# Expert weights loaded and split tile by tile in descending order of expert size, routing counted chunk by chunk from raw rows

## The edit

In the first stage the tile counts are sorted, and the experts take their places ("slots") in descending order of tile count; the second stage uses the same order of experts, and every output copy on ScalarE looks up which expert a slot holds. Only slot 0's weights are loaded and split ahead of the tiles; for slot `j` the loads, the rounding on ScalarE, the subtraction on VectorE and the stores of low parts are placed among the eight tiles from `8 * (j - 1)` on. For this the tile loops of ScalarE and VectorE of the first stage are unrolled. GpSimd has no part in the splits any more. Logits of the first stage come from transposed raw rows and a gate weight whose column means are taken off; the reciprocal deviation is multiplied in later. ScalarE applies the norm instead of VectorE. Top-2 and counts are made chunk by chunk in the first stage, the counts by pairs of matmuls a row tile instead of a scan and three matmuls; the second stage makes them with the same 64 matmuls after its last logits. The gates are computed in the expert stage, after the first tile's rows are in. The copy of `x` to the DRAM rows that take the sums moves to the start.

```diff
@@ -246,100 +250,77 @@
...
+        MIN_TILES = L * TOPK // P // E
+
+        def load_up(q, j, e):
+            k = slice(j * DC, (j + 1) * DC)
+            q.dma_start(w11_raw[:, k, :], w11[bass.ds(e, 1)].rearrange("e (c p) i -> p (e c) i", p=P)).then_inc(w11_in, 16)
+            q.dma_start(w12_raw[:, k, :], w12[bass.ds(e, 1)].rearrange("e (c p) i -> p (e c) i", p=P)).then_inc(w12_in, 16)
+
+        def load_down(q, e):
+            for h in range(2):
+                q.dma_start(w2_stage[h].rearrange("p (c d) -> p c d", d=D),
+                            w2[bass.ds(e, 1)].rearrange("e (c p) d -> p (e c) d", p=P)[:, 2 * h:2 * h + 2, :]).then_inc(s_w2[h], 16)
+
+        def expert_of_slot(q, j):
+            return q.value_load(order[0:1, j:j + 1].bitcast(I32), min_val=0, max_val=E - 1)
...
+            def load_x(k):
+                sp.dma_start(x_all[:, k * G:(k + 1) * G, :], rows(x, k)).then_inc(x_all_in[k], 16)
+
...
-                for b in range(2):
-                    sp.wait_ge(x_in[b], j * 16 + 16)
-                    load_x(j * 2 + (b + 2), b)
+            for k in range(1, NCH):
+                load_x(k)
             sp.dma_start(pw_sb, pw.rearrange("(c p) d -> p c d", p=P)).then_inc(s_setw, 16)
             sp.dma_start(wint_sb, wint.rearrange("(c p) n -> p c n", p=P)).then_inc(s_setw, 16)
             sp.dma_start(woutt_sb, woutt).then_inc(s_setw, 16)
+            sp.dma_start(x1_dram[0:L, :].rearrange("(p t) d -> p (t d)", p=P), x.rearrange("(p t) d -> p (t d)", p=P)).then_inc(x1_out, 16)
 
...
-
...
-                sp.wait_ge(w2_lo_out[b], 16 * (W2_PIECES // 4))
+            for k in range(NCH):
+                sp.wait_ge(norm_ready, k + 1)
+                sp.dma_start(rows(xn_dram, k), xn[k % 2]).then_inc(xn_out[k % 2], 16)
+
+            sp.wait_ge(order_ready, 1)
+            e = expert_of_slot(sp, 0)
+            load_up(sp, 0, e)
+            load_down(sp, e)
+
+            def store_gates(r):
+                sp.wait_ge(gates_ready, r + 1)
+                sp.dma_start(gates_dram.rearrange("(p t) e -> p (t e)", p=P), logits[:].rearrange("p t e -> p (t e)")).then_inc(gates_out, 16)
+
+            def load_w2_lo(r):
+                for j in range(E):
+                    b = j % 2
+                    if j == 0:
+                        sp.wait_ge(tiles_ready, r + 1)
+                    if r == 0:
+                        for h in range(2):
+                            sp.wait_ge(w2_lo_out[h], 16 * (j + 1))
+                    if j >= 2:
+                        used = sp.value_load(tile_ends[0:1, j - 2:j - 1], min_val=0, max_val=ET) + (r * ET + 1)
+                        sp.wait_ge(ye_done, used)
+                    if 16 * j + E * 16 * r > 0:
+                        sp.wait_ge(w2_lo_in, 16 * j + E * 16 * r)
+                    sp.dma_start(w2_lo[:, b * IC:(b + 1) * IC, :].bitcast(F32).rearrange("p c d -> p (c d)"),
+                                 w2_lo_dram[:, j * IC * D:(j + 1) * IC * D]).then_inc(w2_lo_in, 16)
+                sp.wait_ge(w2_lo_in, E * 16 * (r + 1))
+
+            store_gates(0)
+            load_w2_lo(0)
             sp.dma_start(inx_sb, in_x.rearrange("(c p) n -> p c n", p=P)).then_inc(s_attw, 16)
             sp.dma_start(ing_sb, in_gate.rearrange("(c p) n -> p c n", p=P)).then_inc(s_attw, 16)
...
@@ -406,11 +387,27 @@
...
+            nc.gpsimd.memset(ones, 1.0)
+            nc.gpsimd.memset(ones_f, 1.0)
+            link(nc.gpsimd.memset(before, 1.0))
+            nc.gpsimd.affine_select(out=before, in_=before, compare_op=ALU.is_gt, fill=0.0, base=0, pattern=[[1, P]], channel_multiplier=-1)
+            nc.gpsimd.iota(place_row, pattern=[[-1, P], [0, TOPK]], base=0, channel_multiplier=0, allow_small_or_imprecise_dtypes=True)
...
+            def rsqrt_x(k, b):
+
+                pool.wait_ge(mv_ready, k + 1)
+                here = slice(k * G, (k + 1) * G)
+                nc.gpsimd.tensor_scalar(vars_[:, b, 1, :], mv[:, b, :, 0], -1.0, None, ALU.mult)
+                nc.gpsimd.tensor_tensor(vars_[:, b, 0, :], mv[:, b, :, 1], ln_eps[:], ALU.add).then_inc(rstd_step, 1)
+                pool.wait_ge(rstd_step, k + 1)
+                nc.gpsimd.tensor_tensor(x1_rstd[:, here], vars_[:, b, 0, :], neg_half[:], ALU.pow).then_inc(x_rstd, 1)
+                pool.wait_ge(x_rstd, k + 1)
+                nc.gpsimd.tensor_tensor(x1_mean[:, here], vars_[:, b, 1, :], x1_rstd[:, here], ALU.mult).then_inc(rstd_ready, 1)
...
             for k in range(NCH):
-                rsqrt_ln(k, k % 2)
-                if k >= 4:
-                    low_part(k - 4)
...
+                rsqrt_x(k, k % 2)
             experts(0)
...
+            def high_up(j):
+
+                k = slice(j * DC, (j + 1) * DC)
+                act.wait_ge(w11_in, 16 * (j + 1))
+                nc.scalar.activation(w11_hi[:, k, :], w11_raw[:, k, :], ACT.Copy).then_inc(hi11_ready, 1)
+
+            def high_value(j):
+
+                k = slice(j * DC, (j + 1) * DC)
+                act.wait_ge(w12_in, 16 * (j + 1))
+                nc.scalar.activation(w12_hi[:, k, :], w12_raw[:, k, :], ACT.Copy).then_inc(hi12_ready, 1)
+
+            def high_down(j):
+
+                for h in range(2):
+                    k = slice(j * IC + 2 * h, j * IC + 2 * h + 2)
+                    act.wait_ge(s_w2[h], 16 * (j + 1))
+                    nc.scalar.activation(w2_hi[:, k, :].rearrange("p c d -> p (c d)"), w2_stage[h], ACT.Copy).then_inc(hi2_ready, 1)
+
+            def store_low(j):
+
+                for h in range(2):
+                    act.wait_ge(lo2_ready, 2 * j + h + 1)
+                    at_ = (j * IC + 2 * h) * D
+                    act.dma_start(w2_lo_dram[:, at_:at_ + 2 * D], w2_stage[h]).then_inc(w2_lo_out[h], 16)
+                k = slice(j * DC, (j + 1) * DC)
+                for ready, lo, dram in ((lo11_ready, w11_lo, w11_lo_dram), (lo12_ready, w12_lo, w12_lo_dram)):
+                    act.wait_ge(ready, j + 1)
+                    act.dma_start(dram[:, j * DC * I:(j + 1) * DC * I], lo[:, k, :].bitcast(F32).rearrange("p k i -> p (k i)")).then_inc(lo_out, 16)
+
+            def weights_step(t):
+
+                j, s = t // MIN_TILES + 1, t % MIN_TILES
+                if t == 0:
+                    store_low(0)
+                if j < E:
+                    if s == 0:
+                        load_up(act, j, expert_of_slot(act, j))
+                    if s == 1:
+                        for h in range(2):
+                            act.wait_ge(w2_lo_out[h], 16 * j)
+                        load_down(act, expert_of_slot(act, j))
+                    if s == 3:
+                        high_up(j)
+                    if s == 4:
+                        high_value(j)
+                    if s == 5:
+                        high_down(j)
+                    if s == 7:
+                        store_low(j)
...
@@ -615,7 +604,8 @@
                     if not (isinstance(t, int) and t < 2):
                         act.wait_ge(added, t * 16 + 16 * (base - 1))
                     both = act.value_load(eid[0:1, bass.ds(t + 2, 1)], min_val=0, max_val=E * E - 1)
-                    e = (both >> (E - 1).bit_length()).with_bounds(min_val=0, max_val=E - 1)
+                    j = (both >> (E - 1).bit_length()).with_bounds(min_val=0, max_val=E - 1)
+                    e = act.value_load(order[0:1, bass.ds(j, 1)].bitcast(I32), min_val=0, max_val=E - 1)
...
                 act.wait_ge(slots_ready, r + 1)
                 act.wait_ge(tiles_ready, r + 1)
-                for t in range(XG):
+                unrolled = ET if r == 0 else XG
+                for t in range(unrolled):
                     tile(t, t // XG, t % XG)
-                with act.Fori(0, ET // XG - 1) as h:
-                    for q in range(XG):
-                        tile(h * XG + (q + XG), h + 1, q)
-                for t in range(ET // XG * XG, ET):
-                    tile(t, t // XG, t % XG)
+                    if r == 0:
+                        weights_step(t)
...
+            def apply_x(k, b):
+
+                act.wait_ge(rstd_ready, k + 1)
+                if k >= 2:
+                    act.wait_ge(xn_out[b], 16 * (k // 2))
+                for t in range(k * G, (k + 1) * G):
+                    last = nc.scalar.activation(xn[b][:, t % G, :], x_all[:, t, :], ACT.Identity, scale=x1_rstd[:, t:t + 1], bias=x1_mean[:, t:t + 1])
+                last.then_inc(norm_ready, 1)
+
+            for k in range(NCH):
+                rows_t(k, k % 2)
+                if k > 0:
+                    logits_out(k - 1, k - 1)
+                    apply_x(k - 1, (k - 1) % 2)
             logits_out(NCH - 1, NCH - 1)
-            high_w12(NCH - 2, NCH // 2 - 1, 0)
+            apply_x(NCH - 1, (NCH - 1) % 2)
             router_exp(0)
+            high_up(0)
+            high_value(0)
+            high_down(0)
             experts(0)
...
+            def top2(r, t0, t1):
+
```

(215 more changed lines are left out.)

297 lines of the change are left out of this document (50 added, 247 removed).

## The computation

```python
def ffn(x, Wg, W11, W12, W2):            # 8 experts, hidden 512, top 2
    gate_scores = softmax(x @ Wg)
    topk_scores, topk_idx = top_k(gate_scores, 2)
    topk_scores = topk_scores / (topk_scores.sum(-1, keepdims=True) + 1e-08)
    gate = einsum('bsh,ehi->bsei', x, W11)
    value = einsum('bsh,ehi->bsei', x, W12)
    fused = gate * sigmoid(gate) * value
    expert_out = einsum('bsei,eih->bseh', fused, W2)
    return sum over the 2 chosen experts of topk_scores * expert_out

x = x + 0.5 * ffn(layernorm(x), ...)
x = x + mixer(layernorm(x), ...)   # RMS norm, projections, width-3 conv, forward and backward scans over the rows, gate
x = x + 0.5 * ffn(layernorm(x), ...)
```

## Baseline

| | |
|---|---|
| time, median of 3 runs | 1054.82 us (1053.02 to 1055.31) |
| profiled execution: its own time | 1055.08 us |
| profiled execution: span | 1053.3 us |
| mean granted TensorE clock | 0.958 of full speed |
| TensorE busy (matmuls) | 904.8 us, 86% |
| VectorE busy | 611.2 us, 58% |
| ScalarE busy | 345.8 us, 33% |
| GpSimd busy | 638.1 us, 61% |
| chain that ended last | PE 69%, DVE 11%, issue 6%, DMA 6%, POOL 5%, ACT 1% |

### One profiled run, no edit

The page is one execution under the profiler, slowest core; times in us unless marked ns, Lnnn a source line. Parts: engine busy times, 40 slices in busy tenths (PEclk is TensorE's granted clock), DMA queues, the critical chain, the costliest instruction groups (busy, mean ns, idle before and its releaser), DMA issues.

```text
span 1053.3 us, 20189 instructions
## 1 busy us (share of the span) xinstructions
PE 904.8 (86%) x5286; PEld 784.2 (74%) x5287; DVE 611.2 (58%) x1465; ACT 345.8 (33%) x639; POOL 638.1 (61%) x562
## 2 busy tenths in 40 slices
PE   4843569999999999993998897279999999999995
PEld 4832358888888888883776676258888888888884
DVE  6599525555555555554774885955555555555552
ACT  2454113333333333330233651013333333333331
POOL 3566157777777777763320874047777777777763
PEclk9999989999999999997899997579999999999998
DMA  8964867433333343332220553623333343433332
GB/s 280 323 211 140 272 201 212 100 71 56 76 71 61 71 80 51 56 42 60 82 64 14 161 178 121 299 81 56 77 71 60 71 78 53 75 60 68 60 46 31
DMA packets 75758, 111.62 MB, mean 106 GB/s; under 512 B 11600, under 2 KB 60624, under 8 KB 75408
## 3 DMA queue, kind: packets, MB, share of 16 engines
q0 software_dynamic: 31808, 37.83, 22.4%
q1 hardware_dynamic: 37376, 65.03, 18.2%
q10 hardware_dynamic: 6544, 8.40, 2.3%
HBM read 66.79 MB, written 48.63 MB: 110 GB/s over the span
## 4 chain that ended last, share of the span: by engine, by line
PE 69%; DVE 11%; issue 6%; DMA 6%; POOL 5%; ACT 1%; SPq 0%; POOLq 0%; DVEq 0%; ACTq 0%
PE bank L1230 37%; PE bank L1255 18%; PE bank L1239 6%; PE bank L1222 3%; DVE work L824 2%; DMA x_all<-x 2%; PE bank L1346 2%; POOL seq L441 1%; DVE work L881 1%; DMA x_rows<-yb,idx_i 1%; DVE bnst L812 1%; PE bank L1181 1%; DVE w_lo L1020 1%; DVE work L843 1%; POOL rstd L420 1%
## 5 line engine op out<-in xcount | busy, mean ns | idle before, releaser
L940 DVE TENSOR_TENSOR sg<-sg,bank 128x512 f32<-128x512 f32 x142 | 97.8, 689 | 320.2 <-ACT sg L627 320.2
L1230 PE MATMUL bank<-w_hi,xt_hi 128*128 x568 | 239.6, 422 | 10.8 <-DVE xt_lo L929 9.3
L1230 PE MATMUL bank<-w_hi,xt_lo 128*128 x568 | 225.9, 398 | 0.0
L1230 PE MATMUL bank<-w_lo,xt_hi 128*128 x568 | 223.5, 393 | 0.0
L619 ACT ACTIVATE yb<-bank,gates_in 128x256 f32<-128x256 f32 x142 | 67.4, 475 | 446.1 <-DMA out_rows<-yb,idx_i 205.0
L467 POOL DMA_INDIRECT xg<-xn_rows,idx_i x142 | 140.5, 990 | 88.1 <-DVE idx_i L895 45.4
L471 POOL DMA_INDIRECT gates_in<-gate_rows,idx_g x142 | 135.1, 952 | 72.3 <-issue 42.6
L1255 PE MATMUL bank<-w_hi,ft_hi 128*128 x568 | 159.5, 281 | 7.8 <-ACT yb L619 4.9
L1255 PE MATMUL bank<-w_hi,ft_lo 128*128 x568 | 159.6, 281 | 0.0
L1255 PE MATMUL bank<-w_lo,ft_hi 128*128 x568 | 159.5, 281 | 0.0
L480 POOL DMA_INDIRECT out_rows<-yb,idx_i x71 | 114.5, 1613 | 63.9 <-ACT yb L619 55.3
(11 more groups left out here) (183 smaller groups left out, 1265.3 us busy)
## 6 DMA issues: line engine op xcount, KB each, us to landing
w_lo<-w_lo_rows SPq DMA_DIRECT2D x16, 512.0 KB
w_lo_rows<-w_lo SPq DMA_DIRECT2D x16, 512.0 KB, 3.4
work<-x_rows SPq DMA_DIRECT2D x16, 512.0 KB, 3.8
w_lo<-w_lo_rows SPq DMA_DIRECT2D x2, 4096.0 KB, 17.5
x_all<-x SPq DMA_DIRECT2D x8, 512.0 KB, 5.0
xn_rows<-work ACTq DMA_DIRECT2D x8, 512.0 KB, 5.9
seq<-w ACTq DMA_DIRECT2D x8, 512.0 KB, 7.1
gate<-w SPq DMA_DIRECT2D x8, 512.0 KB, 5.4
```

Source lines behind the costliest of these rows:

```text
L940: nc.vector.tensor_tensor(sg[p], sg[p], ps_g[p][:], ALU.mult).then_inc(f_step, 1)
L1230: last = nc.tensor.matmul(dst[p][:], xt[p][:, c, :], of(w), start=(c == 0 and n == 0), stop=(c == DC - 1 and n == len(parts) - 1))
```

## Measured

Faster: a run takes 2.2% less time than it did.

The kernel after takes 1031.01 us (median of 4 runs, 1030.44 to 1032.05) against 1054.88 us for the kernel before on the same chip, a ratio of 0.9778 with a 95% interval of 0.9761 to 0.9795. The profiled execution has a span of 1029.4 us, 23.9 us less than before.

A forecast was written before the change was run, and what follows sets the result against it. The prediction took TensorE to bound both expert stages at 4.85 us a tile. An earlier start saves 35 us, less 7 inside the tiles and 5 for second-stage counts: 23 us less, 1032 us, range 1016 to 1047.

The forecast's parts named there:

- tiles start earlier than 131.9 us by: First stage: the effective start of the tiles moves from 132 to near 97 us, 35 us off.
- given back inside the tiles: First stage: splits, loads and stores among the tiles delay the sigmoid and meet gathers and scatters, 7 us.
- given back in the second stage and behind the first: Second stage: the counts become 64 matmuls after the last logits, on the path, plus 5 us.
- The effective start of the tiles: First stage: its tiles would fit before its end at 476.2 us if they began at 131.9; near 97 after.
- the 26.4 us piece: First stage, after the last gather: 26.4 us without named work, while the last weight splits and stores are done.
- The start of the tiles: First stage: last logits near 61 us, then the router, putting the effective start near 97 us.
- the second stage's 32.8: Router: 32.8 us from index search to first up matmul in the second stage, against 43.9 in the first.
- The 7 us added to the second stage's router: First-stage router: about 1.5 us for the search's last piece, 1.5 for the sort, 4 for slot 0's residuals and gates.
- The chunk pace of about 6 us on TensorE: Before the first stage's tiles: transposes, logits and counts take about 6 us a chunk, 48 for eight.
- 4.45 us of index search: First-stage router: index search, now done by chunk, comes off the second stage's 32.8 us, 4.45 us less.
- The second stage's counts: Second-stage router: counts become 64 matmuls after the last logits, on the path, plus 5 us.
- The way to a slower kernel: Tiles: second register load and splits push the sigmoid past its slack, 0.35 us a tile, about 1082 us; slower 0.04.

## Afterwards

### Why the prediction was right in its sum and wrong in three of its terms

**The measured outcome.** The kernel is 23.9 us faster because the tiles of the first expert stage begin 32.6 us earlier (first up product at 84.21 us instead of 116.84). The main cause is that the weights of seven experts are no longer loaded, split and stored ahead of them. With GpSimd's subtractions gone, VectorE has the list of rows 12.5 us sooner after the index search; the last logits come 8.4 us sooner; and from the list of rows to the first up product it takes 6.0 us less, since before VectorE made the gates and four low parts of `w2` there and waited 3.9 us for a store, by the profile. The index search, made chunk by chunk, gives the other 5.7. Of the 32.6 us, 6.7 go back inside the tiles and 2.0 behind the stage. The forecast was 1032 us, 23 less; the time is 1031.01. GpSimd's part and the search were tested by changing one thing at a time, as told below; the 8.4 us fit the smaller traffic, but the norm on ScalarE and the logits from raw rows fall into the same stretch and were not tried alone.

**The sum came out by luck.** The forecast counted from 131.9 us, the time from which 71 steady tiles of 4.85 us reach the end of the first stage before. Set against what the traces show:

| term | forecast | measured |
|---|---|---|
| tiles start earlier than 131.9 us by | 35 | 47.7 |
| given back inside the tiles | 7 | 21.8 |
| given back in the second stage and behind the first | 5 | 2.0 |
| sum | 23 | 23.9 |

The first two terms missed by 12.7 and 14.8 us in opposite directions, and the third made up for the rest.

**The effective start of the tiles was the right measure.** The prediction took 71 tiles of 4.85 us back from the stage's end: 131.9 us before. After, 450.32 - 344.35 = 106.0, so the stage gained 25.9 us. The forecast's terms for the stage, 35 off and 7 given back, make 28.

**The cause given for the 26.4 us piece was wrong.** Before, GpSimd stands for 26.4 us after the first four gathers. The prediction put that down to the last weight splits and stores, which end at 112 us. What GpSimd waits for is the gates' store, issued from SyncE's queue at 133.09 behind a copy of `x` of 16.4 us and two loads of `w2`'s low parts. From the first up product to 145.13 TensorE lost 15.0 us, as it had the up products of three and a half tiles and one down product to do within that time. With the copy alone moved to the start, the loss fell to 5.0 us and the kernel took 1053.0 us instead of 1054.62: the last logits came 9.4 us later, as the DMA queues were already busy 0.90 of the time until then. So this reordering had no gain to offer. A store of the gates ahead of the copy could still have had one; it was not tried. In the kernel after, 12.8 MB move up to the last logits instead of 18.9, the gates are stored at 87.53 us, and GpSimd waits 5.2 us for them.

**The start of the tiles was put too late.** The sum gave 61 us for the last logits and some 35 us from there to the tiles, 96 to 97 in all; it was 56.0 and 28.2. The starting numbers were read a little wrong: the kernel before has its last logits at VectorE at 64.6 us and not near 61, and the 43.9 us set against the second stage's 32.8 end with the last gather's issue, not with the first up product, which comes 49.9 us after the index search begins. The 7 us added to the second stage's router for the sort, the last chunk's piece, slot 0's residuals and the gates cost almost nothing in the end. The last chunk's piece takes 1.07 us, the sort 0.45 and its one-hot 0.24; the counts and the one-hot, made by chunk, give as much back. Slot 0's residuals of `w11` and `w12` are made while the first rows are gathered, those of `w2` and the gates while TensorE does the first up product. The chunk pace of about 6 us on TensorE was near (5.5), and it is what holds there: with the copy of `x` taken out of the first 60 us the last logits came only 0.6 us earlier and the time was 1031.61.

**The gain from VectorE's router was in the forecast only through the second stage's rows.** The prediction used the second stage's 32.8 us because nothing like the splits runs there, and that was right. From the end of the search to the list of rows, VectorE took 34.05 us in the kernel before while GpSimd subtracted, 22.3 in its second stage with the same code and GpSimd idle, and 21.52 in the first stage of the kernel after. With ten GpSimd subtractions put back into the kernel after, the stretch went to 28.2 us and the kernel to 1039.58. So GpSimd's contention is shown as a cause: 6.6 us for 12.05 us of its work within the stretch. The kernel before had 18.3 us of it there and took 11.8 us more than with GpSimd idle, 0.64 us for each us of that work against 0.55.

**The search by chunk pays more than its own price.** The prediction took off 4.45 us of index search. Done in one piece at the end, search and counts bring 9.0 us to the first tile and 11.4 us to the whole.

**The price inside the tiles was too low by a factor of three.** 7 us were put on it, from splits of 1 us each and bursts of 1.5 MB. The stage loses 21.8 us over steady tiles. With rounding and subtraction alone it loses 6.0, with loads and stores alone 16.0. The term that was missing is the time that ScalarE spends issuing DMAs: four stores are 1.96 us of its stream in front of a sigmoid, and TensorE waits for the rows behind it. The bursts that the forecast did name hardly show: the chain of waits holds three late landings of scatters in the kernel after, at one place, and none with loads and stores alone.

**The second stage's counts.** Forecast 5 us; from the last logits to the first up product it is 37.2 us instead of 35.1. The stretch from the chosen experts to the first use of the counts grew from 1.6 to 4.3 us, and the rest of the router gave some back.

**The way to a slower kernel came true in part.** The second register load before each output copy, together with the splits, was to stretch every tile by 0.35 us, 50 us in all. Tiles without weight work did not stretch: the second stage's take 344.9 us in place of 344.2, and steady tiles of the first 4.82 to 4.85. But where weight work makes ScalarE the last to finish, the load is on the chain of waits: at 14 places of the first stage, 7.9 us in all, within the 21.8. Behind the last tiles it adds 0.6 us to each output copy (1.28 us of the chain from the last down product to the copy, where the kernel before has 0.67).

### What to carry to other kernels

Move work that belongs to a later part of a loop out of the prologue when the prologue's queues are full; here a copy moved alone only changed which wait ended last. When such work goes among the tiles of a compute loop, price the issue of its DMAs and its register loads on the engine that issues them as well as its arithmetic, and look at which engine's next operation stands right behind. Check terms and not only the sum: here two terms missed by 13 and 15 us with opposite signs.

### What the runs showed of the hardware

- A tiny VectorE operation can be longer by most of a GpSimd operation: 0.89 us instead of 0.18 for 8 numbers read from SBUF, while GpSimd subtracts 128x512 f32 blocks of 1.3 us; read from PSUM a like operation took 0.17. Maxima and sums did not slow (0.17 and 0.22 us).
- Issuing a 256 or 512 KB DMA costs ScalarE 0.4 to 0.8 us each, during which its next activation does not start. The Trainium skill, page "Trainium Kernel Development and Optimization", section "Key Constraints", says that DMAs of the SP, ACT and POOL queues run on the same 16 DMA engines, so that issuing from several engines only saves issue time. No run here compares several issuing engines; the traces show that issue time on a compute engine is itself a cost.
- A value that ScalarE reads from SBUF into a register ahead of an activation takes 0.5 to 0.6 us of its stream (114.45 to 114.96 and 114.99 to 115.61 us in the kernel after). It cost nothing where another engine came last, and stood on the chain of waits where ScalarE did.
- A DMA wait of 14.59 us on the chain was worth 0.6 us: without it the last chunks ran that much earlier, since TensorE could catch up.
